# Attention stage of a vision tower kernel: keys of head 1 issued first, value tiles by transposes, a new table of steps, and the row maxima turned by one transpose and spread by a masked product on VectorE

### Which function is being tuned?

```python
def _L1_attn_ref(x, Q, K, VO):          # x: layer norm of h, [4, 784, 64]
    q = jnp.einsum('btd,hrd->bhtr', x, Q)          # Q, K: [8, 32, 64]
    k = jnp.einsum('bud,hrd->bhur', x, K)
    scores = jnp.einsum('bhtr,bhur->bhtu', q, k) / sqrt(64)
    attn = jax.nn.softmax(scores, axis=-1)
    ctx = jnp.einsum('bhtu,bud->bhtd', attn, x)
    return jnp.einsum('bhtd,hde->bte', ctx, VO)    # summed over heads
```

### Which lines change?

Six things are done together. The GpSimd queue issues the keys of head 1 first, and the sync queue takes head 1's queries before head 0's and then the keys of head 0. The two rows of the stacks become eight: one transpose turns the 98 x 8 tile of the maxima, and VectorE multiplies the turned rows, broadcast four times, with a mask of four blocks (blocks) into Qs; ScalarE no longer copies them. The ring's releases are counted without the turns, which have a semaphore of their own. Six value tiles are made by transposes of all 128 rows in place of matmuls with half an identity. The five matmuls of zeros ahead of head 1's first tile go, and single ones are put at six steps. The table of steps is new.

```diff
 SLOTS = 3
 BOTH = 2 * (D + 1)
 DIRECT = 4
-POOL_KEYS = (0, 2, 4, 5)
-BY_LANES = 8
+POOL_KEYS = (1, 2, 4, 5)
+STACK_ORDER = (1, 0, 2, 3, 4, 5, 6, 7)
 FIRST_STEP = -4
-TILE_STEPS = (-4, -4, -4, -4, -2, -1, 0, 1, 3, 3, 5, 6, 9, 10, 11, 14,
-              15, 17, 18, 20, 21, 22, 24, 26, 28, 31, 32, 34, 37, 37, 41, 44)
-TURN_STEPS = (-2, 5, 11, 18, 22, 32, 38, 48)
-PROJECTION_STEPS = (-4, -4, -1)
-VALUE_STEP = 2
-CONTEXT_STEPS = ((9, 9, 9, 16, 16, 20, 20),
-                 (25, 30, 30, 35, 35, 35, 39),
-                 (46, 46, 46, 46, 48, 48, 48),
-                 (55, 56, 56, 56, 56, 56, 56))
-COPY_STEPS = (20, 39, 48, 56)
-OUT_STEPS = (42, 50, 52, 56)
+TILE_STEPS = (-4, -4, -4, -4, -3, -2, 0, 1, 4, 5, 5, 9, 10, 11, 12, 13,
+              15, 15, 19, 20, 24, 24, 27, 27, 31, 31, 36, 36, 39, 39, 41, 42)
+TURN_STEPS = (-2, 5, 12, 19, 25, 31, 39, 46)
+PROJECTION_STEPS = (-4, -3, -1)
+VALUE_STEP = 4
+CONTEXT_STEPS = ((9, 9, 11, 13, 13, 18, 22),
+                 (25, 25, 30, 30, 34, 34, 34),
+                 (38, 38, 38, 40, 40, 47, 47),
+                 (56, 56, 56, 56, 56, 56, 56))
+COPY_STEPS = (22, 34, 47, 56)
+OUT_STEPS = (45, 49, 52, 56)
 LOWEST = -44.0
 WARM_START, WARM_WEIGHTS, WARM_CONSTANTS, WARM_ROWS, WARM_STACKS = 11, 3, 2, 4, 3
-WARM_PARTS, WARM_KEYS, WARM_SUM = 4, 5, 6
+WARM_PARTS, WARM_SUM = 4, 6
+FILL_STEPS = (-4, -3, -2, 0, 1, 2)
 HG = 4
 E0, E1 = 4, 8
 PAIRS = E1 // 2
...
-        Qs = sb("Qs", [3 * R + 2, HEADS, HALF], F32R)
-        Ks = sb("Ks", [3 * R + 2, HEADS, TOK], F32R)
+        Qs = sb("Qs", [3 * R + 2 * NT, HEADS, HALF], F32R)
+        Ks = sb("Ks", [3 * R + 2 * NT, HEADS, TOK], F32R)
...
-        mT = sb("mT", [2 * NT, 2, T], F32R)
+        blocks = sb("blocks", [2 * NT, NT])
...
@@ -270,6 +272,7 @@
             SLOTTED += [("tile", k) for k in at_step(TILE_STEPS, s)] + [("out", m) for m in at_step(OUT_STEPS, s)]
         RING_AT = {item: i for i, item in enumerate(ORDER)}
         SLOT_AT = {item: i for i, item in enumerate(SLOTTED)}
+        RELEASED_AT = {item: i for i, item in enumerate(item for item in ORDER if item[0] != "turn")}
 
         def ring_bank(kind, n):
             return SCORE_BANKS[RING_AT[kind, n] % len(SCORE_BANKS)]
...
-            for n in range(HEADS):
+            for n in STACK_ORDER:
                 query_stack(sync, n)
                 if n not in POOL_KEYS:
                     key_stack(sync, n)
-                if n >= BY_LANES + 2:
...
@@ -346,12 +340,15 @@
             pool.wait_ge(cleared, 1)
             nc.gpsimd.memset(VB[:, :, :], 0.0).then_inc(cleared, 1)
             pool.wait_ge(cleared, 2)
-            nc.gpsimd.memset(Ks[3 * R:3 * R + 2, :, :].bitcast(F32), 1.0).then_inc(cleared, 1)
+            nc.gpsimd.memset(Ks[3 * R:3 * R + 2 * NT, :, :].bitcast(F32), 1.0).then_inc(cleared, 1)
             pool.wait_ge(cleared, 3)
             nc.gpsimd.memset(QZ[:, :, :].bitcast(F32), 0.0).then_inc(cleared, 1)
             pool.wait_ge(cleared, 4)
...
             pool.wait_ge(cleared, 5)
+            pool.wait_ge(table_in["tok"], 16)
+            nc.gpsimd.tensor_tensor(blocks[:, :], A("ident", 2 * NT)[:, 0:NT], A("ident", 2 * NT)[:, NT:2 * NT], ALU.add).then_inc(cleared, 1)
+            pool.wait_ge(cleared, 6)
 
             for n in range(2):
                 pool.wait_ge(normed, 2 * POOL3 + n + 1)
@@ -384,7 +381,7 @@
             for n in range(3):
 
                 hi, lo = parts(n, 1)
-                pool.wait_ge(ring_done, RING_AT["project", n] + 1)
+                pool.wait_ge(ring_done, RELEASED_AT["project", n] + 1)
                 nc.gpsimd.tensor_tensor(lo, whole[:, n, :], hi.bitcast(F32), ALU.subtract).then_inc(qk_lo[1], 1)
                 pool.wait_ge(qk_lo[1], n + 1)
             for n in POOL_KEYS[2:]:
...
-            def max_rows(n):
-                turned = P[:, ring_bank("turn", n), :]
-                scalar.wait_ge(ring_full, RING_AT["turn", n] + 1)
-                if n < BY_LANES:
...
             def exponentials(s):
                 n, u = divmod(s, KT)
                 scalar.wait_ge(ring_full, RING_AT["score", s] + 1)
...
@@ -816,7 +801,11 @@
 
                 at = RING_AT[kind, n]
                 if at >= len(SCORE_BANKS):
-                    pe.wait_ge(ring_done, at - len(SCORE_BANKS) + 1)
+                    last = ORDER[at - len(SCORE_BANKS)]
+                    if last[0] == "turn":
+                        pe.wait_ge(rows_ready, last[1] + 1)
+                    else:
+                        pe.wait_ge(ring_done, RELEASED_AT[last] + 1)
                 elif SCORE_BANKS[at] == HT_BANK:
                     pe.wait_ge(out_started, 1)
 
...
                 slot_free("tile", k)
-                if k == NT:
-                    busy(WARM_KEYS, CTX_BANK)
                 if n > 0 and t == 0:
                     stack_in(n)
                 for c in range(2):
...
@@ -858,13 +845,7 @@
             def max_turn(n):
                 pe.wait_ge(mhl_ready, n + 1)
                 ring_free("turn", n)
-                turned = P[:, ring_bank("turn", n), :]
-                if n < BY_LANES:
-                    for t in range(NT):
-                        last = nc.tensor.transpose(turned[0:2, t * T:(t + 1) * T], mhl[:, n % 2, 2 * t:2 * t + 2].bitcast(F32), A("ident", T)[:, 0:T])
-                else:
-                    last = nc.tensor.transpose(turned[0:2 * NT, 0:T], mhl[:, n % 2, :].bitcast(F32), A("ident", T)[:, 0:T])
-                last.then_inc(ring_full, 1)
+                nc.tensor.transpose(P[0:2 * NT, ring_bank("turn", n), 0:T], mhl[:, n % 2, :].bitcast(F32), A("ident", T)[:, 0:T]).then_inc(ring_full, 1)
 
             def project(n):
                 ring_free("project", n)
@@ -874,10 +855,7 @@
 
                 n, u = divmod(s, KT)
                 if u == 0:
-                    if n < BY_LANES:
-                        pe.wait_ge(ring_done, RING_AT["turn", n] + 1)
-                    else:
-                        pe.wait_ge(max_in[n], 16)
+                    pe.wait_ge(rows_ready, n + 1)
                     if n == 0:
                         stack_in(n)
                 ring_free("score", s)
...
@@ -911,12 +889,10 @@
             def turn_values():
 
                 mine, other = A("ident")[:, 0:D], A("ident")[:, D:128]
-                for j in range(KT):
-                    dst = P[0:TK, XV_BANK, j * D:(j + 1) * D]
-                    if (j + 1) * TK <= HALF:
-                        mm(dst, xhat[:, j * TK:(j + 1) * TK], mine)
-                    elif j * TK >= HALF:
-                        mm(dst, xhat[:, j * TK - HALF:(j + 1) * TK - HALF], other)
+                for j in (6, 5, 4, 0, 1, 2):
+                    h = j // (KT // 2 + 1)
+                    at = j * TK - h * HALF
+                    nc.tensor.transpose(P[0:TK, XV_BANK, (j - h) * D:(j - h + 2) * D], xhat[:, at:at + TK], A("ident"))
                 pe.wait_ge(straddle_in, 2)
                 dst = P[0:TK, XV_BANK, KT // 2 * D:(KT // 2 + 1) * D]
                 mm(dst, straddle[:, :], mine, True, False, skip_group_check=True)
@@ -927,6 +903,10 @@
                     score(s)
                 for n in at_step(TURN_STEPS, s):
                     max_turn(n)
+                for n in at_step(FILL_STEPS, s):
+                    if s > VALUE_STEP:
+                        pe.wait_ge(xv_done, 1)
+                    busy(1, CTX_BANK)
                 for k in at_step(TILE_STEPS, s):
                     max_tile(k)
                 for n in at_step(PROJECTION_STEPS, s):
...
@@ -1238,11 +1218,19 @@
                 vector.wait_ge(max_done, SLOT_AT["tile", NT * n + NT - 1] + 1)
                 if n >= 2:
                     vector.wait_ge(ring_full, RING_AT["turn", n - 2] + 1)
-                pattern = "p (t k) -> p k t" if n < BY_LANES else "p (k t) -> p k t"
-                hi, lo = (mhl[:, n % 2, :].rearrange(pattern, k=2)[:, k, :] for k in range(2))
+                hi, lo = (mhl[:, n % 2, :].rearrange("p (k t) -> p k t", k=2)[:, k, :] for k in range(2))
                 step(nc.vector.tensor_copy(hi, nmx[:, n % 2, :]))
                 own()
                 nc.vector.tensor_tensor(lo, nmx[:, n % 2, :], hi.bitcast(F32), ALU.subtract).then_inc(mhl_ready, 1)
+
+            def max_rows(n):
+
+                if n == 0:
+                    vector.wait_ge(cleared, 6)
+                vector.wait_ge(ring_full, RING_AT["turn", n] + 1)
+                turned = P[0:2 * NT, ring_bank("turn", n), 0:T].unsqueeze(1).broadcast_to([2 * NT, NT, T])
+                nc.vector.tensor_tensor(Qs[3 * R:3 * R + 2 * NT, n, :].rearrange("p (t q) -> p t q", t=NT), turned,
+                                        blocks[:, :].unsqueeze(2).broadcast_to([2 * NT, NT, T]), ALU.mult).then_inc(rows_ready, 1)
 
             def head_values(m):
 
@@ -1260,13 +1248,16 @@
                 nc.vector.tensor_tensor(part[:, m % 2, :, :, :], got[:, :, :, 0:D], zi[:, m % 2, :, :].unsqueeze(3).broadcast_to([T, 2, NT, D]),
```

(36 more changed lines are left out.)

### What did one profiled run look like?

How to read it: one execution, slowest core, us unless ns; L and a number is a source line. 1 busy time by engine, 2 the same in 40 slices (tenths; PEclk the granted TensorE clock), 3 DMA queues, 4 the chain that set the end, 5 groups by cost and what they waited for, 6 DMA issues and landing times.

```text
span 131.1 us, 1928 instructions; the slowest of 8 cores (128.5 to 131.1 us)
## 1 busy us (share of the span) xinstructions
PE 119.5 (91%) x661; PEld 67.8 (52%) x661; DVE 73.9 (56%) x201; ACT 68.5 (52%) x154; POOL 27.7 (21%) x40
## 2 busy tenths in 40 slices
PE   6897999869999999999999999999999999999920
PEld 2346725434553473664874755655684573455500
DVE  0294574835993354782986777868573050396610
ACT  3005787777696155215683956866782670154400
POOL 8930030502300001446480000000013043001200
PEclk9999999999999999999999999999999999999995
DMA  3999930000000000384566540000000000000020
GB/s 45 255 256 281 277 86 2 0 2 0 0 0 0 5 0 0 90 217 134 125 156 156 123 107 0 0 0 0 5 0 2 0 0 5 0 0 0 0 92 0
DMA packets 3896, 7.94 MB, mean 61 GB/s; under 512 B 972, under 2 KB 2252, under 8 KB 3888
## 3 DMA queue, kind: packets, MB, share of 16 engines
q1 hardware_dynamic: 3360, 6.48, 19.2%
q0 software_dynamic: 384, 1.20, 3.9%
q10 hardware_dynamic: 144, 0.15, 0.4%
HBM read 3.92 MB, written 0.30 MB: 32 GB/s over the span
## 4 chain that ended last, share of the span: by engine, by line
PE 64%; DVE 11%; ACT 10%; DMA 8%; issue 2%; SPq 1%; DVEq 0%; ACTq 0%
PE P L587 60%; DMA weights_mid<-table_mid 8%; ACT rs L418 2%; ACT rs L420 2%; PE P L864 2%; DVE nmx L1233 1%; DVE xhat L1098 1%; ACT L435 1%; DVE above L1173 1%; DVE eb3r L1139 1%; ACT sq L428 1%; DVE OUT L1278 1%; PE P L950 1%; ACT act L460 1%; SPq L318 1%
## 5 line engine op out<-in xcount | busy, mean ns | idle before, releaser
L1233 DVE TENSOR_REDUCE nmx<-P 98x1 f32<-98x784 f32 x32 | 29.9, 969 | 11.8 <-PE P L587 11.5
L587 PE MATMUL P<-zeros 128*128 128x512 bf16 x77 | 22.8, 410 | 1.3 <-DVE zeros L1012 1.0
L541 ACT ACTIVATE PT<-P 112x392 f32<-112x392 f32 x42 | 18.7, 498 | 7.9 <-PE P L587 7.7
L587 PE MATMUL P<-PT,XV 112*64 112x392 f32 x84 | 20.6, 501 | 0.0
L587 PE MATMUL P<-Qs,Ks 98*112 98x392 f32 x56 | 17.8, 368 | 0.1
L587 PE MATMUL P<-Ks,Qs 96*98 96x392 f32 x56 | 14.8, 354 | 0.2
L587 PEld LDWEIGHTS P<-Qs,Ks 98*112 98x112 f32 x56 | 9.3, 174 | 7.5 <-issue 4.8
L587 PEld LDWEIGHTS P<-zeros 128*128 128x128 bf16 x77 | 7.0, 106 | 11.2 <-issue 5.3
L401 POOL TENSOR_TENSOR OUT<-OUT,part 98x256 f32<-98x256 f32 x6 | 4.4, 729 | 36.9 <-DVE part L1260 36.6
L587 PEld LDWEIGHTS P<-PT,XV 112*64 112x64 f32 x84 | 7.0, 136 | 7.0 <-issue 5.0
L587 PE MATMUL P<-first_layers,XV 112*64 112x392 f32 x28 | 10.5, 503 | 0.0
(11 more groups left out here) (217 smaller groups left out, 195.8 us busy)
## 6 DMA issues: line engine op xcount, KB each, us to landing
Qs<-QH SPq DMA_DIRECT2D x16, 49.0 KB, 1.9
Ks<-KH POOLq DMA_DIRECT2D x8, 98.0 KB, 3.0
Ks<-KH SPq DMA_DIRECT2D x8, 98.0 KB, 2.1
weights_moe<-table_moe SPq DMA_DIRECT2D x1, 640.5 KB, 11.5
XT<-xt SPq DMA_DIRECT2D x2, 294.0 KB
XF<-xf SPq DMA_DIRECT2D x2, 294.0 KB, 7.1
weights_att<-table_att SPq DMA_DIRECT2D x1, 544.5 KB, 12.8
weights_mid<-table_mid SPq DMA_DIRECT2D x1, 516.5 KB, 10.1
```

Source lines behind the costliest of these rows:

```text
L541: nc.scalar.activation(PT[n % SLOTS][:, u, :], P[0:TK, ring_bank("score", s), 0:HALF], ACT.Exp, scale=float(D) ** -0.5)\
L587: return nc.tensor.matmul(dst, lhsT, rhs, start=start, stop=stop, **more)
L1233: nc.vector.tensor_reduce(nmx[:, k // NT % 2, k % NT:k % NT + 1], P[0:T, b0:b0 + 2, 0:HALF], AX.XY, ALU.max, negate=True)\
```

### How long did it take before?

| | |
|---|---|
| time, median of 3 runs | 133.48 us (132.95 to 133.5) |
| the profiled execution: its time | 132.95 us |
| its span on the slowest core | 131.1 us (cores 128.5 to 131.1 us) |
| TensorE matmuls busy | 119.5 us (91% of the span) |
| VectorE busy | 73.9 us (56%) |
| ScalarE busy | 68.5 us (52%) |
| GpSimd busy | 27.7 us (21%) |
| share of the chain that ended last: TensorE, VectorE, ScalarE | 64%, 11%, 10% |

### Did it help?

The edit saved 2.4% of the run time.

The changed kernel takes 130.02 us (median of 6 runs, 129.61 to 132.32) against 133.24 us (132.86 to 134.81) for the kernel before, run beside it. The ratio is 0.9757, 95% interval 0.9728 to 0.9787: faster by 2.4%. The prediction was 130.7 us, between 129.3 and 133.0.

A forecast was written before the change was run, and what follows sets the result against it. The prediction took TensorE to bound the attention stage: gains of 2.0, 0.65 and 1.2 us, together 3.8 us, less 1.0 us of waits on VectorE, made 2.8 us net, or 130.7 us, between 129.3 and 133.0.

The forecast's parts named there:

- One transpose for four saves 2.0 us of TensorE: Attention stage, turning the maxima: one transpose replaces four, about 0.25 us for each of eight heads, 2.0 us saved.
- Value tiles by transposes save 0.65 us: Value tiles on TensorE: six transposes at about 0.085 us replace twelve instructions of 1.30 us, 0.65 us saved.
- Head 1's keys first, and the start closes up: 1.2 us: Stage start: head 1's first tile runs 1.5 to 2 us earlier, six fillers take 0.25 us back; 1.2 us gained.
- Waits on VectorE's products give 1.0 us back: Masked products on VectorE, eight of 0.57 us between row maxima: TensorE's next score waits, returning 1.0 us.
- the forecast's rival: VectorE becomes the limit, TensorE stalls about 0.6 us per head beyond the saving: 134.5 us; slower was given 0.10.

### Why the prediction came out nearly right, and which of its steps failed

The main cause: the change takes about 2.5 us of work out of TensorE's queue in the attention stage, 2.02 us of it by the single transpose of the maxima, and the new table of steps places VectorE's new work where TensorE hardly waits for it. The stage, from ScalarE's first copy of the queries out of PSUM to its last copy of the context, went from 61.15 to 58.54 us. The forecast was 2.8 us for the whole kernel, and 3.2 us were measured, but two of its four terms were wrong and nearly cancelled: 1.2 us of gain and 1.0 us of loss that both measured nothing. That the number came out close was in that part luck.

1. *One transpose for four saves 2.0 us of TensorE.* Right. In the chain of waits a turn fell from 0.34 to 0.09 us. With every turn issued four times in the changed kernel, the stage took 2.02 us more.

2. *Value tiles by transposes save 0.65 us.* Right in kind, a little too much: 1.14 us became 0.65 us by the starts in the timeline, 0.49 us. No kernel tested this term by itself. Two kernels that differ in it and in the engine that writes the rows, ScalarE or VectorE (the new steps and keys alone in the kernel before, and the changed kernel with every turn issued four times), lie 0.61 us of stage apart, so the 0.49 us is argued and not shown alone. The estimate had taken the length of the twelve instructions, 1.30 us, in which the next ones already begin.

3. *Head 1's keys first, and the start closes up: 1.2 us.* Wrong. This is the step that failed on the gain's side. Head 1's first tile for the maxima did run 2.3 us earlier, counted from ScalarE's first copy of the queries, and the first score 0.9 us earlier. But with the new steps, the six single matmuls of zeros (the fillers) and the new order of keys alone in the kernel before, that tile also ran 2.3 us earlier and the first score 0.6 us, and the stage took 61.17 us against 61.15 us: nothing. The forecast took the five matmuls of zeros ahead of that tile for a hole that closes, and priced the six fillers as one more than before, 0.25 us. They hold the queue nearly as long as the hole did: the five of before took 1.30 us, and five fillers in the same stretch take about 1.15 us, an estimate from the starts of the matmuls around them. So the tile moved ahead of other work and almost nothing left the queue. Behind the start, TensorE's weight loads wait 6.1 us for exponentials where they waited 4.0 us, in that kernel and in the changed one alike; which waits took the small rest wasn't settled. The order of the keys is needed all the same by steps that put that tile early: with head 0's keys first and the new steps the kernel took 136.15 us, since TensorE stood still for about 2 us (1.89 us on core 0) and its granted clock fell from 1.00 to 0.50, the lower of its two levels (1.2 of 2.4 GHz). That the rate falls after TensorE has been idle is also what the Trainium skill says (TensorE: Matmul & The Clock Gate, Part 1), and this trace agrees: on core 1 it was down to 0.50 when TensorE began again.

4. *Waits on VectorE's products give 1.0 us back.* Wrong in the changed kernel, where no such cost shows: with the product cut from 392 to 8 columns, from 0.56 to 0.16 us for each head, the stage took 58.56 us instead of 58.54 us. It would have been far too little with the old steps: those steps with everything else new took 133.4 us against 132.45 us, 0.7% slower than the kernel before, with a stage of 62.09 us, and TensorE's weight loads waited 4.9 us for products and maxima. So the forecast's rival, that VectorE becomes the limit and the kernel ends slower, was the true course of this change without its table of steps. The prediction had priced the products and never asked where the new table puts them: six of the eight turns and most tiles for the maxima stand at other steps than before, a turn by up to three steps.

The parts don't add up on the side of the old steps: there the new work cost 0.94 us of stage (62.09 less 61.15), on the side of the new steps it gained 2.63 us (61.17 less 58.54). Neither the steps nor the new work, the lighter turns with their products and the value tiles, was worth anything without the other.

Of the 3.2 us between the two medians the stage explains 2.61 us. The stretch from the last copy of the context to the store's issue is 13.99 us in both. The remaining 0.6 us would have to lie before the stage or after the store's issue, where the cores of each kernel differ among themselves by more than that; no run here tells what it is. Part of it may be scatter: the kernel with the 8-column product, whose stage is as long, was 2.2% faster than the kernel before beside it (ratio 0.9783), where the changed kernel was 2.4% faster.

### What carries over to other kernels?

When work moves to another engine, its price is set by where it stands in that engine's queue, not by its length or by the engine's busy share: the same 0.56 us product cost nothing with one table of steps and stood in TensorE's way with another, where the kernel was slower than before the change. Count as gain only what leaves the queue of the engine that limits. An earlier start is no gain by itself: a hole that closes counts only if what is put elsewhere to fill time does not take it back. And when a change is a bundle, run each half alone in both directions, as halves may be worth nothing, or less, without each other.

### What did the runs show of the hardware?

The price of one small transpose in a full TensorE queue is about 0.09 us of the chain, and it didn't matter how many columns it turns: four transposes of 98 x 2 took 0.34 us in the kernel before, four of 98 x 8 took 0.34 us as well. Its record is 248 ns long (mean of eight), so the record's length is no price. The first and last turn of the changed kernel took 0.18 and 0.22 us of the chain.

On VectorE the product of 8 partitions and 392 columns took 0.56 us, as long as the 128-partition subtraction of 392 columns out of PSUM (0.57 us), and of 8 partitions and 8 columns it took 0.16 us: the columns set its time and not the partitions.

With head 0's keys issued first under the new steps, the fall of the clock cost more than the wait that led to it: 2.99 us on core 0 against 2.25 us. When it fell differed between the cores, though all of them stood still for 1.9 to 2.3 us. On core 0 TensorE had work again: the granted clock was still 1.00 from 60 to 62 us, and 0.50 from 64 to 68 us. On core 1 it fell while TensorE stood still (0.85 as the mean from 58 to 60 us, in which no matmul ran), and was 0.50 from 60 to 62 us, when the work had come.
